# Writing out all 16 batches of two attention layers for every engine, in place of a loop over pairs of batches

**Profiler page.** The page is one execution under the profiler, slowest core; times in us unless marked ns, Lnnn a source line. Parts: engine busy times, 40 slices in busy tenths (PEclk is TensorE's granted clock), DMA queues, the critical chain, the costliest instruction groups (busy, mean ns, idle before and its releaser), DMA issues. The chain is left out here.

```text
span 3806.9 us, 73749 instructions
## 1 busy us (share of the span) xinstructions
PE 3455.6 (91%) x22304; PEld 2606.0 (68%) x22304; DVE 2048.9 (54%) x5674; ACT 2183.3 (57%) x5133; POOL 1389.4 (36%) x1722
## 2 busy tenths in 40 slices
PE   7999999999999969999999968988888888888886
PEld 5766767667667658888888856666656565656664
DVE  3444545445455535555555545565656565656665
ACT  4555655555565534444444436666666666666665
POOL 2343333333333410111111114554545454545555
PEclk9999999999999989999999989999999999999999
DMA  2011111121111121111111121111111111111100
GB/s 94 20 65 38 37 38 37 38 73 37 38 37 37 34 98 58 58 61 54 59 58 66 50 88 42 37 37 38 37 38 37 38 37 38 37 38 37 37 18 26
DMA packets 103353, 175.74 MB, mean 46 GB/s; under 512 B 4288, under 2 KB 83392, under 8 KB 102976
## 3 DMA queue, kind: packets, MB, share of 16 engines
q1 hardware_dynamic: 102976, 171.21, 13.1%
HBM read 120.86 MB, written 37.75 MB: 42 GB/s over the span
## 5 line engine op out<-in xcount | busy, mean ns | idle before, releaser
L349 ACT ACTIVATE a_probs<-a_neg_s,a_neg_max 128x512 f32<-128x512 f32 x1280 | 914.4, 718 | 640.6 <-DVE a_neg_max L469 638.2
L469 DVE CUSTOM_DVE_ANT_0 a_neg_s<-a_sc,a_adj 128x512 f32<-128x512 f32 x1280 | 808.6, 687 | 270.4 <-PE a_sc L672 234.6
L263 POOL TENSOR_SCALAR a_probs<-a_probs,a_row_inv,a_row_keep 128x512 f32<-128x512 f32 x768 | 581.1, 769 | 737.6 <-DVE a_row_inv L482 737.5
L683 PE MATMUL a_tp<-a_ident,a_probs 128*128 128x128 f32 x5120 | 722.9, 282 | 118.2 <-ACT a_pt L358 97.6
L683 PEld LDWEIGHTS a_tp<-a_ident,a_probs 128*128 128x128 f32 x5120 | 578.9, 143 | 348.8 <-issue 140.1
L358 ACT ACTIVATE a_pt<-a_tp 128x512 f32<-128x512 f32 x960 | 563.0, 587 | 226.9 <-PE a_tp L683 226.8
L263 POOL TENSOR_SCALAR a_probs<-a_probs,a_row_inv 128x512 f32<-128x512 f32 x512 | 351.6, 701 | 788.2 <-DVE a_row_inv L482 788.1
L672 PE MATMUL a_sc<-a_k_t,a_q_t 32*128 32x512 f32 (+1 forms) x2560 | 484.1, 645 | 38.1 <-issue 37.5
L695 PE MATMUL a_rb<-a_pt,a_v 128*32 128x256 f32 (+1 forms) x5120 | 441.3, 387 | 15.7 <-ACT a_pt L358 14.5
L695 PEld LDWEIGHTS a_rb<-a_pt,a_v 128*32 128x32 f32 (+1 forms) x5120 | 230.0, 121 | 295.6 <-issue 190.6
L869 ACT ACTIVATE ff_tanh<-ff_ring,ff_b_half 128x512 f32<-128x512 f32 x192 | 132.2, 689 | 410.5 <-PE ff_ring L1014 410.5
(11 more groups left out here) (106 smaller groups left out, 5826.2 us busy)
## 6 DMA issues: line engine op xcount, KB each, us to landing
a_adj<-in_adj_dram SPq DMA_DIRECT2D x32, 1024.0 KB, 7.9
a_x_in<-in_x_dram SPq DMA_DIRECT2D x16, 768.0 KB, 6.2
a_y<-in_x_dram SPq DMA_DIRECT2D x16, 768.0 KB, 4.7
attended_dram<-a_y SPq DMA_DIRECT2D x16, 768.0 KB, 3.6
ff_a_in<-attended_dram SPq DMA_DIRECT2D x16, 768.0 KB, 4.4
ff_a_res<-ff_a_in SPq DMA_DIRECT2D x16, 768.0 KB, 3.5
ff_x_res<-in_x_dram SPq DMA_DIRECT2D x16, 768.0 KB, 4.5
layer_dram<-ff_y SPq DMA_DIRECT2D x16, 768.0 KB, 3.6
```

Source lines behind the costliest of these rows:

```text
L263: pool.tensor_scalar(out=place, in0=place, scalar1=row_inv[:, n % 2, k:k + 1], scalar2=row_keep[:, n % 2, k:k + 1] if L.guard else 1.0, op ...
L349: act.activation(probs[:, (4 * n + k) % PR], neg_s[:, (4 * n + k) % NR], ACT.Exp, scale=-1.0, bias=neg_max[:, n % 2, k:k + 1], accum_out=r ...
L469: dve.tensor_tensor_reduce(out=neg_s[:, (4 * n + k) % NR], in0=sc[:, k], in1=adj_sb[par][:, t], scale=-L.adj_factor, scalar=3.0e38, op0=AL ...
L683: last = pe.transpose(tp[:, k % 2, c * P:(c + 1) * P], probs[:, (4 * n + k) % PR, c * P:(c + 1) * P], ident[:])
```

**Starting point.**

| | before |
|---|---|
| median of 3 runs | 3809.87 us |
| profiled execution | 3808.73 us, its span 3806.9 us |
| granted TensorE clock, mean | 0.966 |
| PE / PEld busy | 3455.6 us (91%) / 2606.0 us (68%) |
| ACT / DVE / POOL busy | 2183.3 (57%) / 2048.9 (54%) / 1389.4 us (36%) |
| layer 0, feed-forward, layer 1 begin at | 0, 1350, 2253 us |
| q8 and q14 "instruction" traffic | 2.88 and 1.65 MB |
| instructions in the span | 73749 |

**Computes.**

```python
# layer 0: 8 heads of 48
scores = einsum('bhqd,bhkd->bhqk', q, k) * scaling + adj[:, None]
ctx = einsum('bhij,bhjd->bhid', softmax(scores), v)
x = rmsnorm(x + ctx @ wo + bo, alpha1, gamma1)
x = rmsnorm(x + silu(x @ w1 + b1) @ w2 + b2, alpha2, gamma2)
x = layernorm(x0 + x)
# layer 1: 12 heads of 32, bias adj + adj
scores = einsum('bqhd,bkhd->bhqk', q, k) * scale + 2 * adj[:, None]
scores = where(any(scores != 0), scores, -inf)      # by row
out = einsum('bhqk,bkhd->bqhd', nan_to_num(softmax(scores)), v) @ Wo.T + bo
x = layernorm(x + out)
```

**Patch.**

`loops` no longer opens a hardware loop: it calls the body of a batch 16 times with a constant batch number and parity, for each of the five engines and in both attention layers. The work, its order on each engine, the buffers and the values waited for are as before; the code of batches 2 to 13 is now twelve bodies in place of two. The feed-forward layer keeps its loop.

```diff
-        def loops(eng, batch):
-            batch(0, 0)
-            batch(1, 1)
-            with eng.Fori(1, B // 2 - 1) as r:
-                batch(r * 2, 0)
-                batch(r * 2 + 1, 1)
-            batch(B - 2, 0)
-            batch(B - 1, 1)
+        def loops(batch):
+            for i in range(B):
+                batch(i, i % 2)
...
-            loops(sp, batch)
+            loops(batch)
...
-            loops(pool, batch)
+            loops(batch)
...
-            loops(act, batch)
+            loops(batch)
...
-            loops(dve, batch)
+            loops(batch)
...
-            loops(pe, batch)
+            loops(batch)
```

**After the run.** The kernel now needs 1.7% less time.

| | before | after |
|---|---|---|
| median | 3809.2 us (3807.36 to 3812.22, 4 runs) | 3745.7 us (3743.95 to 3748.08, 4 runs) |
| ratio, 95% interval | | 0.9833 (0.9816 to 0.985) |
| profiled execution, its span | 3808.73, 3806.9 us | 3743.95, 3742.2 us |
| granted TensorE clock, mean | 0.966 | 0.972 |

The account below looks back on a forecast made before the run. The prediction took TensorE to bound the kernel where the change acts. Removing ten jumps, 5 x 6.7 + 5 x 5.3 = 60 us, gave 3810 - 60 = 3750 us, range 3738 to 3766 us.

Parts of the forecast that it names:

- The main cause: Both attention loops: ten backward jumps cost 5 x 6.7 + 5 x 5.3 = 60 us, which the change takes away.
- The step on waits: Waits in written-out batches: constants instead of registers gain nothing; 79.36 us written out, 79.29 us inside the loop.
- The rival: Each engine stops entering code not run before: 20 more batch changes, about 6 us each, some 3930 us; slower 0.02.
- The two sizes: Cost per jump from store intervals: 6.7 us in layer 0 (86.02 against 79.29), 5.3 in layer 1 (98.26 against 92.95).
- the clock would dip: At the former jumps the clock may dip without their pauses; a reason for the range, no size given.
- the direct sign of the loss: TensorE's score matmul, ten times, waited for nothing the trace shows: 37.5 us in all, up to 5.8 us at once.

**Why the prediction was right, and where its terms were off.**

- **The main cause, as predicted: the ten backward jumps of the two loops.** The prediction read a jump's cost off the time between stored batches, which was longer wherever the loop jumped back, and took ten of them away: 60 us. The change took them away, and the kernel went from 3809.2 to 3745.7 us, 63.5 us less. With the jumps alone taken away, and the waits on registers and their arithmetic left in place (73679 instructions in the span, 73749 with the loop), it took 3747.91 us.
- **What a jump costs is a stop until the code at its target has come in.** With the same loop and the same ten jumps, each announced at the top of its turn, the kernel took 3757.29 us: the jumps became free, and TensorE stopped once in each layer instead, 2.51 and 3.30 us, where the loop was left for code that had not been announced. In the trace of the kernel before, a 16 KB "instruction" packet on the queue that brings TensorE's code ends 1.5 to 1.9 us before TensorE goes on, at all ten of its stops. The Trainium skill, "Runtime: NRT & Kernel Launch", section "Instruction fetch mechanics", says that a taken branch whose target lies outside the code that an engine holds forces a fetch before execution goes on, and that straight code is fetched ahead; the traces agree, with stops up to 5.8 us at TensorE's jumps and none for "issue" in its multiplying once all batches are written out. The time that the Trainium skill gives for the branch itself ("Advanced Engine Details and Errata", section "Control Flow Timing": about 108 ns for compare-and-branch) is a small part of the 6 to 7 us that a jump costs here; no run times the branch by itself.
- **The step on waits held.** The prediction counted nothing for waits on constants in place of registers, because a written-out batch took 79.36 us and one inside the loop 79.29 us. With the batch number still in a register, and no jumps, the kernel was 2.2 us slower than after the change (3747.91 against 3745.7 us), with ranges that overlap.
- **The rival did not come true.** It had every first entry into code stop the engine, 3930 us; TensorE passes through the written-out batches, one after another, without such a stop.
- **The two sizes were off, in opposite ways.** The prediction put 6.7 us on a jump of layer 0 and 5.3 us on one of layer 1, together 60 us. Measured over the five pairs of batches with a jump in each, from the store of batch 1 to that of batch 11, they are 6.0 us (824.33 to 794.40 us in all) and 7.0 us (955.61 to 920.46 us), together 65.1 us. That one term was too high (by 3.6 us over five jumps) and the other too low (by 8.6 us), so that they partly cancel in the sum, is luck. For layer 0 it took one pair of intervals, 86.02 and 79.29 us, among the costliest; the five intervals with a jump run from 85.08 to 86.05 us. For layer 1 it subtracted an interval inside a turn, 92.95 us, that was itself not clean: an undisturbed batch takes 92.17 us. The prediction checked the two bodies of the loop against each other in layer 0 alone; in layer 1 neighbouring intervals can differ without a jump (94.13 and 90.31 us after the change). The stop of 5.33 us is also not the whole cost, since TensorE came out of it at half the granted clock and its next eight score matmuls took 2.09 in place of 1.14 us. The prediction feared that the clock would dip without the pauses; its mean rose from 0.966 to 0.972, and TensorE is busy 20.4 us less for the same 22304 matmuls (3455.6 to 3435.2 us).
- **What the prediction did not say: whose jump.** It took TensorE's stops for the direct sign of the loss and said only in passing that the other engines stop as well; after it I expected that writing out TensorE alone would bring back some 30 to 40 us. It brought nothing (3815.7 us), because VectorE stops at its own jump at the same time: for 3.77 and 1.24 us in layer 1, about as long as TensorE did (5.3 us), and for 4.46 and 4.37 us in layer 0, longer than TensorE (2.1 us). With TensorE and VectorE written out and the other three engines in their loops the kernel took 3749.4 us. So stops of several engines at the same point overlap, and one hides the other.

Not shown: why VectorE stops twice at a jump. It runs one score sum of the new turn and then stands again, as it would if its first instruction ended one piece of code and the next piece had to be fetched too. The trace with TensorE alone written out fits that: at each jump of layer 0 an 8 KB "instruction" packet of q14, a queue that serves the engines beside TensorE, ends 1.9 to 2.1 us before the first stop ends and another 1.8 us before the second. No run moved the head of the loop to try it. Both stops of layer 0 last 4.3 to 4.6 us, with a batch's loads on the DMA engines; in layer 1 the second falls behind the loads and lasts 1.1 to 1.3 us. Whether a load issued elsewhere would shorten the stops was not tried. Nor is it known why the feed-forward layer, whose code is the same, takes 905.2 to 905.7 us in the four kernels in which TensorE's batches are written out and 902.5 to 902.9 us in the three in which they are not.

**What to carry to other kernels.**

A hardware loop whose body is long can cost several microseconds at every turn, in a pipeline that otherwise never drains; look for waits for "issue" at the first instruction of the body, and compare the time of whole turns with and without the jump, not of neighbouring intervals, to price them. Do it for every engine: a stop on one engine can hide an equal one on another, so taking away one alone may bring nothing. Where writing out is too much code, an announced jump brought 51 of the 63.5 us here with the loop kept.

**What the runs showed that was not expected.**

- Waits on registers cost next to nothing: some 5600 more instructions in the span and 2.2 us more in the medians (3747.91 against 3745.7 us), with ranges that overlap.
- An announced jump that is not taken is dearer than a plain exit: 4.7 us in layer 0 and 8.1 us in layer 1, where the exit of the plain loop cost nothing to be seen (79.36 us against 79.29 us inside a turn of layer 0).
- With ScalarE, GpSimd and SyncE alone in their loops nothing is lost at the jumps, where TensorE and VectorE lose 6 to 7 us. Whether their code comes in time, or they merely wait for the other two anyway, was not told apart.
